# Gram triangles: sets in four 1 MB lots, flips on two row tiles, products two lots behind the flips

## The diff under test

A set is loaded in four lots of 1 MB (32 batches, eight from each quarter of the set). Each transpose takes 64 partitions (a row tile) of a lot's rows, so there are 128 of them to a set, and successive ones alternate between the upper and the lower row tile, which write to different banks. A lot's flips fill four banks in two steps; ScalarE empties three banks and VectorE one. The products of a lot come after the flips of the lot two further on. A set is stored half a set later than before. The hints and the parts that they point to are gone; the loop of TensorE has branches for the last set and waits on counts held in registers.

```diff
SETS = B // P
-    HALVES = 2
-    LOT = HALF // HALVES
-    FLIPS = LOT * F // P
-    LOTS = HALVES * QUADS
+    STEPS = 4
+    LOT = HALF // STEPS
+    FLIPS = QUADS * LOT * F // P
+    LOTS = SETS * STEPS
     BANK = 512
-    PER_BANK = BANK // P
+    TILES = 2
+    TILE = P // TILES
+    PER_BANK = BANK // TILE
+    FLIP_BANKS = FLIPS // PER_BANK * TILES
+    assert FLIP_BANKS == 4 and LOT * F == BANK and SETS % 2 == 0
...
-    x_lots = x.rearrange("(s q e b) f d -> s e q (b f) d", q=QUADS, e=HALVES, b=LOT)\
-              .rearrange("s e q (p j) d -> s e q p j d", j=FLIPS)
+    x_lots = x.rearrange("(s q k b) f d -> s k q (b f) d", q=QUADS, k=STEPS, b=LOT)\
+              .rearrange("s k q (p j) d -> s k q p j d", j=FLIPS)
...
-        x_rows = sb("x_rows", [P, LOTS, FLIPS, D])
-        x_flipped = sb("x_flipped", [P, HALVES, QUADS, LOT * F])
+        x_rows = sb("x_rows", [P, STEPS, FLIPS, D])
+        x_flipped = sb("x_flipped", [P, STEPS, QUADS * LOT * F])
...
-        flip_ps = ps("flip_ps", [P, RING * BANK])
-        wide_ps = ps("wide_ps", [P, LOT * F])
-        narrow_ps = ps("narrow_ps", [P, HALVES, LOT * HALF])
+        flip_ps = ps("flip_ps", [P, FLIP_BANKS * BANK])
+        wide_ps = ps("wide_ps", [P, 2, BANK])
+        narrow_ps = ps("narrow_ps", [P, 2, BANK])
...
+        def flips_of(k, n):
+            h, i = n // TILES, n % TILES
+            rows = x_flipped[:, k].rearrange("d (i p h j) -> d i h p j", i=TILES, p=TILE, j=PER_BANK)
+            flips = flip_ps[:, :].rearrange("d (n j p) -> d n p j", j=PER_BANK, p=TILE)
...
+            for n in range(STEPS):
+                load(n)
             for n in range(LOTS):
-                load(n)
-            for n in range(SETS * LOTS):
-                s, e, q = n // LOTS, n // QUADS % HALVES, n % QUADS
-                if n + LOTS < SETS * LOTS:
-                    sp.wait_ge(flip_in_psum, (n + 1) * BANKS)
-                    load(n + LOTS)
-                elif n % LOTS < BEYOND:
-                    sp.wait_ge(flip_in_psum, (n + 1) * BANKS)
-                    sp.dma_start(x_rows[:, n % LOTS, 0, :], x_lots[s, e, q][:, 0, :]).then_inc(x_loaded[n % LOTS], 16)
-                if n % LOTS == LOTS - 1 and s >= 1:
-                    store_set(s - 1)
+                if n + STEPS < LOTS:
+                    sp.wait_ge(flip_in_psum, (n + 1) * TILES)
+                    load(n + STEPS)
+                if n % STEPS == 1 and n >= 2 * STEPS:
+                    store_set(n // STEPS - 2)
+            store_set(SETS - 2)
...
+            def flip(k, h):
+                for j in range(h * PER_BANK, (h + 1) * PER_BANK):
+                    for i in range(TILES):
+                        rows = slice(i * TILE, (i + 1) * TILE)
+                        at = (h * TILES + i) * BANK + j % PER_BANK * TILE
+                        t = pe.transpose(flip_ps[:, at:at + TILE], x_rows[rows, k, j, :], ident[rows, rows])
+                t.then_inc(flip_in_psum, 1)
+            def flip_first(k, loaded, before, count):
+                pe.wait_ge(x_loaded[k], SET)
+                pe.wait_ge(first_two_out[before], count)
+                pe.wait_ge(x_loaded[k], loaded)
+                flip(k, 0)
...
+            def all_out(k, count):
...
+                    pe.wait_ge(third_out[k], count)
+                    pe.wait_ge(fourth_out[k], count)
...
-            def hint_in_first(s):
-                with pe.If(s == 0):
-                    pe.reg_mov(never, 0)
-                    at = pe.mark_branch_hint_location()
-                return at
-            def never_to(part, hint):
-                here = f"short_of_{part}"
-                pe.br_ne(never, 0, on_true=part, on_false=here).branch_hint(hint)
-                nc.switch_bb(here)
...
+            for k in range(AHEAD):
+                pe.wait_ge(x_loaded[k], SET)
+                if k >= 1:
+                    pe.wait_ge(first_two_out[k - 1], SET)
+                flip(k, 0)
+                if k >= 1:
+                    all_out(k - 1, None)
+                flip(k, 1)
             with pe.Fori(0, SETS) as s:
-                turn = nc.cur_bb
-                hint = hint_in_first(s)
-                flip_lots(s, range(1, 3))
-                never_to("second_part", hint)
...
+                count = nc.snap((s + 1) * SET, engines=[pe.engine])
+                following = nc.snap((s + 2) * SET, engines=[pe.engine])
+                for k in range(STEPS - AHEAD):
+                    flip_first(k + AHEAD, count, k + AHEAD - 1, count)
+                    all_out(k + AHEAD - 1, count)
+                    flip(k + AHEAD, 1)
+                    products(k)
+                for k in range(STEPS - AHEAD, STEPS):
+                    l = k + AHEAD - STEPS
+                    before, out_count = (l - 1, following) if l >= 1 else (STEPS - 1, count)
+                    if l == 0:
+                        with pe.If(s != SETS - 1):
+                            flip_first(l, following, before, out_count)
+                        all_out(before, out_count)
+                        with pe.If(s != SETS - 1):
+                            flip(l, 1)
+                    else:
+                        with pe.If(s != SETS - 1):
+                            flip_first(l, following, before, out_count)
+                            all_out(before, out_count)
+                            flip(l, 1)
+                        with pe.If(s == SETS - 1):
+                            pe.wait_ge(wide_moved, LOTS - 2)
+                    products(k)
...
+            def flip_out(s, k):
+                lot = s * STEPS + k
+                act.wait_ge(flip_in_psum, lot * TILES + 1)
+                k = k % STEPS
+                act.activation(*flips_of(k, 0), ACT.Copy)
+                act.activation(*flips_of(k, 1), ACT.Copy).then_inc(first_two_out[k], SET)
+                act.wait_ge(flip_in_psum, lot * TILES + 2)
+                act.activation(*flips_of(k, 2), ACT.Copy).then_inc(third_out[k], SET)
...
+                flip_out(s, 0 + AHEAD)
+                if before:
+                    rows_out(p, of, range(0, 5))
+                wide_out(s, parity, 0)
+                if before:
+                    corner_out(p, of, 0)
+                flip_out(s, 1 + AHEAD)
+                if before:
+                    corner_out(p, of, 1)
+                wide_out(s, parity, 1)
+                if before:
+                    rows_out(p, of, range(5, 11))
+                if not last(s):
+                    flip_out(s, 2 + AHEAD)
+                if before:
+                    rows_out(p, of, range(11, 16))
+                wide_out(s, parity, 2)
+                if before:
+                    squares(p, of, range(0, 5))
+                if not last(s):
+                    flip_out(s, 3 + AHEAD)
+                if before:
+                    squares(p, of, range(5, 10))
+                wide_out(s, parity, 3)
+                if before:
+                    squares(p, of, range(10, 16))
```

More of the change, by code:

```diff
@@ L60, in build_gram_triangle @@
         ident = sb("ident", [P, P])
-        flip_ps = ps("flip_ps", [P, RING * BANK])
-        wide_ps = ps("wide_ps", [P, LOT * F])
-        narrow_ps = ps("narrow_ps", [P, HALVES, LOT * HALF])
+        flip_ps = ps("flip_ps", [P, FLIP_BANKS * BANK])
+        wide_ps = ps("wide_ps", [P, 2, BANK])
+        narrow_ps = ps("narrow_ps", [P, 2, BANK])
         zeroed = sem("zeroed")
         ident_ready = sem("ident_ready")
-        x_loaded = [sem(f"x_loaded{i}") for i in range(LOTS)]
+        SET = 16
+        x_loaded = [sem(f"x_loaded{k}") for k in range(STEPS)]
+        first_two_out = [sem(f"first_two_out{k}") for k in range(STEPS)]
+        third_out = [sem(f"third_out{k}") for k in range(STEPS)]
+        fourth_out = [sem(f"fourth_out{k}") for k in range(STEPS)]
         flip_in_psum = sem("flip_in_psum")
-        flip_by_act = sem("flip_by_act")
-        flip_by_dve = sem("flip_by_dve")
         wide_in_psum = sem("wide_in_psum")
@@ L99, in last @@
             return isinstance(s, int) and s == SETS - 1
[L101 to L107, removed]
+        AHEAD = 2
         SQUARES = HALF // 2
@@ L113, in build_gram_triangle, with wide_of @@
         LAST_PARTS = len(LAST_ROWS)
[L115 to L126, removed]
+        def flips_of(k, n):
+            h, i = n // TILES, n % TILES
+            rows = x_flipped[:, k].rearrange("d (i p h j) -> d i h p j", i=TILES, p=TILE, j=PER_BANK)
+            flips = flip_ps[:, :].rearrange("d (n j p) -> d n p j", j=PER_BANK, p=TILE)
+            return rows[:, i, h], flips[:, n]
+        def wide_of(parity, k, cols=slice(0, WIDE)):
+            products = wide_ps[:, k % 2].rearrange("r (b c) -> r c b", c=F)
+            at = k * LOT
+            return columns[parity][:, NARROW + cols.start:NARROW + cols.stop, at:at + LOT], products[:, cols, :]
         def packed(parity, c):
@@ L155, in load @@
             def load(n):
```

(146 more changed lines are left out.)

## The computation

```python
gram = jnp.einsum('bfd,bgd->bfg', dense_features, dense_features)   # (2048, 64, 128) -> (2048, 64, 64)
return gram[:, _IU, _JU]                                            # triu_indices(64, k=1) -> (2048, 2016)
```

## Where the time went without the edit

| | before |
|---|---|
| time, median of three runs (lowest to highest) | 231.84 us (231.29 to 232.5) |
| the profiled execution's own time, and its span | 231.86 us, 229.9 us |
| TensorE matmul busy | 211.1 us (92%) |
| VectorE busy | 174.0 us (76%) |
| ScalarE busy | 122.9 us (53%) |
| GpSimd busy | 67.0 us (29%) |
| load and store queue, share of 16 DMA engines | 91.7%, 83.44 MB |
| chain that ended last, by engine | PE 87%, DMA 5%, issue 3%, DVE 2% |
| mean granted clock of TensorE | 0.982 |

### Profiler output for the unedited kernel

One profiled execution on the slowest core, in us unless ns is written; L12 is line 12 of the kernel. 1 busy time (PEld: TensorE's weight loads), 2 busy tenths in 40 slices (PEclk: granted clock), 3 DMA queues, 4 the chain that ended last, 5 costly groups with the idle time before them and its releaser, 6 DMA issues.

```text
span 229.9 us, 20911 instructions
## 1 busy us (share of the span) xinstructions
PE 211.1 (92%) x9224; PEld 206.9 (90%) x9224; DVE 174.0 (76%) x674; ACT 122.9 (53%) x243; POOL 67.0 (29%) x485
## 2 busy tenths in 40 slices
PE   2973699999999999999999999999999999999960
PEld 2963699999999999999999999999999999999950
DVE  0221298897969798897969797887969797988974
ACT  2650193746648192746548292846557391937441
POOL 1000015070604225070705224060706133160720
PEclk9997999999999999999999999999999999999995
DMA  6999069999999999999999999999999999999044
GB/s 240 416 411 386 18 189 407 408 377 398 406 416 403 411 413 413 408 398 394 414 419 406 408 409 413 411 411 387 415 421 402 409 402 406 404 411 356 12 180 180
DMA packets 21324, 83.83 MB, mean 365 GB/s; under 512 B 2368, under 2 KB 2880, under 8 KB 21312
## 3 DMA queue, kind: packets, MB, share of 16 engines
q1 hardware_dynamic: 21168, 83.44, 91.7%
q10 hardware_dynamic: 144, 0.25, 0.3%
HBM read 67.17 MB, written 16.52 MB: 364 GB/s over the span
## 4 chain that ended last, share of the span: by engine, by line
PE 87%; DMA 5%; issue 3%; DVE 2%; SPq 1%; DVEq 0%
PE flip_ps L206 47%; PE wide_ps L224 26%; PE narrow_ps L230 14%; DMA x_rows<-x_dram 5%; DVE triangles L377 2%; SPq L157 1%; DVE corner L388 0%; DVE columns L363 0%; DVEq L45 0%; DVE triangles L401 0%; DVE corner L386 0%; DVEq L409 0%
## 5 line engine op out<-in xcount | busy, mean ns | idle before, releaser
L206 PE MATMUL flip_ps<-ident,x_rows 128*128 128x128 f32 x1032 | 119.6, 277 | 5.5 <-DMA x_rows<-x_dram 5.5
L206 PEld LDWEIGHTS flip_ps<-ident,x_rows 128*128 128x128 f32 x1032 | 115.1, 143 | 6.6 <-issue 4.2
L146 POOL COPY triangles<-corner 128x7 f32<-128x7 f32 (+30 forms) x479 | 66.3, 197 | 156.9 <-DVE corner L388 156.9
L311 ACT ACTIVATE x_flipped<-flip_ps 128x512 f32<-128x512 f32 x192 | 101.4, 599 | 15.0 <-PE flip_ps L206 14.9
L230 PE MATMUL narrow_ps<-x_flipped 128*32 128x31 f32 x4096 | 91.6, 194 | 5.4 <-issue 5.4
L230 PEld LDWEIGHTS narrow_ps<-x_flipped 128*32 128x32 f32 x4096 | 90.4, 111 | 5.6 <-issue 5.6
L224 PE MATMUL wide_ps<-x_flipped 128*32 128x63 f32 x4096 | 92.6, 222 | 0.0
L224 PEld LDWEIGHTS wide_ps<-x_flipped 128*32 128x32 f32 x4096 | 86.9, 113 | 2.7 <-issue 2.7
L377 DVE STREAM_TRANSPOSE triangles<-columns 128x64 f32<-128x64 f32 x496 | 73.8, 209 | 2.3
L365 DVE COPY columns<-wide_ps 128x504 f32<-128x504 f32 x63 | 43.0, 682 | 31.8 <-PE wide_ps L224 30.2
L320 ACT ACTIVATE columns<-narrow_ps 128x496 f32<-128x496 f32 x32 | 18.7, 585 | 85.3 <-PE narrow_ps L230 85.3
(11 more groups left out here) (5 smaller groups left out, 0.5 us busy)
## 6 DMA issues: line engine op xcount, KB each, us to landing
x_rows<-x_dram SPq DMA_DIRECT2D x128, 512.0 KB, 7.3
out_dram<-triangles SPq DMA_DIRECT2D x15, 1008.0 KB, 8.4
out_dram<-triangles SPq DMA_DIRECT2D x1, 444.0 KB, 2.5
out_dram<-triangles ACTq DMA_DIRECT2D x1, 248.0 KB, 2.1
out_dram<-triangles SPq DMA_DIRECT2D x1, 174.0 KB, 2.5
out_dram<-triangles SPq DMA_DIRECT2D x1, 142.0 KB, 2.5
x_rows<-x_dram SPq DMA_DIRECT2D x1, 64.0 KB, 5.7
```

What stands on the lines that cost most here:

```text
L146: m = pool.tensor_copy(*packed(parity, c))
L206: t = pe.transpose(flip_ps[:, at:at + P], x_rows[:, n // BANKS, j, :], ident[:, :])
L311: act.activation(*flips_of(n), ACT.Copy).then_inc(flip_by_act, 1)
```

## Forecast, written ahead of the run

TensorE and DMA nearly tied before; transfers would set the pace. Start at about 2.4 us, 197 us of transfers, then 5, 9 and 3 us: 216.5 us of span, plus 2 us outside, 218.5 us, range 212 to 229.

## Timing with the edit

The kernel now needs 199.0% more time.

| | before | after |
|---|---|---|
| time, median | 231.94 us (231.29 to 232.5) | 693.16 us (691.98 to 695.68) |
| span of the profiled execution | 229.9 us | 691.6 us |
| TensorE matmul busy | 211.1 us (92%) | 285.6 us (41%) |
| VectorE busy | 174.0 us (76%) | 173.2 us (25%) |
| load and store queue, share of 16 DMA engines | 91.7%, 83.44 MB | 28.9%, 83.37 MB |

The changed kernel takes 2.990 times as long, 95% interval 2.979 to 3.002. It moves nearly the same bytes, VectorE is busy for the same time, and every engine is idle most of the time.

A forecast was written before the change was run, and what follows sets the result against it.

The forecast's parts named there:

- The sum: Whole kernel: transfers begin at about 2.4 us, take 197 us, then 5, 9 and 3 us of ending: 216.5 us of span.
- 80.5 MB of loads and early stores take 197 us at 409 GB/s: Main stretch of transfers, from about 2.4 us: the changed loads were taken to run at 409 GB/s, 197 us.
- chance of 0.13 for slower: Whole kernel: chance given to a slower result, beside 0.83 for faster and 0.04 for within 0.5%.
- The way to slower that was named: TensorE's flips: half transposes take turns, each costing a full one; flips 14.3 us, a set 20 us, about 335 us in all.
- 3.6 to 5 us that were forecast: TensorE's flips of a set: 7.14 us before, expected to fall to this if alternating row tiles overlap.
- Weight loads: TensorE's flips: expected to hold the overlap of row tiles back, to some 5 us a set instead of 3.6 us.
- The gain at the ends: Start and end: some 7 us of dry loads avoided; one or two lots, not a set's products, after the last load.
- mostly covered by four buffered lots: First turn of TensorE's loop: without hints, code stalls as it did for 5.4 us, now mostly hidden by buffered lots.
- some 7 us, up to 30 us: Start of the kernel before: loads ran dry between 24 and 30 us and partly in the stretch before, some 7 us together.
- 199.4: Start of the ending: transfers begin at about 2.4 us and take 197 us, then the last flips and two products follow.
- 17: Ending after the transfers: flips and two products 5 us, triangles 9 us, last stores 3 us.
- 9.3 to 10.7 us that were forecast: Steady stretch: TensorE's time for a set after the change, under the 12.8 us that the set's transfers need.

## Afterwards

### Why the prediction was wrong

The prediction was 218.5 us, within 212 to 229; the kernel took 693.16 us.

**The main cause.** The 1 MB load has an outermost dimension of four (the quarters of a set) and is carried by four of the 16 DMA engines. Between stores the trace shows a share of 0.25 at 106 GB/s, with four packets under way at a time, where the kernel before had 1.02 at 409 GB/s. With only the order of two dimensions turned, so that 32 pieces stand outermost, the changed kernel took 241.29 us; it is called the mended kernel below. With only the source order of its loads turned to four groups outermost (its rows change places), the kernel before took 698.38 us. With eight groups outermost, loads of 1 MB (of consecutive batches) ran at some 210 to 216 GB/s between stores. The Trainium skill states the rule ("DMA: Bandwidth & Descriptors", section "Why a DMA increments its semaphore by 16 and not by 1"): the number of engines is the largest up to 16 that divides the slowest dimension of both sides. The shares with four, eight, 32 and 128 outermost (0.25, 0.5, and about 1 for the last two) agree with it.

**The step that failed.** The sum let "80.5 MB of loads and early stores take 197 us at 409 GB/s": it took a rate read from the loads of before and applied it to a load of another shape. The same bytes at the rate of four engines: 67.1 MB of loads and a quarter of the 16.5 MB of stores are 71.2 MB, at 106 GB/s 672 us. With some 20 us at the ends that is the measured time. The diff had the evidence, in the order of the dimensions, and the prediction counted only bytes. Its chance of 0.13 for slower rested on another mechanism, which follows.

**The way to slower that was named.** The prediction's strongest way to slower was that half transposes take turns and each costs as much as a full one: 335 us. They do not: in the mended kernel the 32 of a lot take 1.22 us, 76 ns a pair against 112 ns for one full transpose (7.14 us for 64). A set's flips need 4.9 us, at the upper end of the 3.6 to 5 us that were forecast. Weight loads, which the prediction gave as what would hold them back, were not tested.

**The gain at the ends.** The prediction expected to gain time at the start, where the loads ran dry, and at the end. The mended kernel was still 3.7% slower than before, where the sum had 216.5 us of span and the trace shows 240.3. The forecast had stalls for code in the first turn "mostly covered by four buffered lots". They were not: TensorE stalled 7.9 us between 14 and 45 us, and the transfers carried 5.0 MB from 18 to 40 us where 409 GB/s is 9.0 MB, a loss of 9.7 us. Before, 18 to 36 us carried 3.7 MB of 7.4, a loss of 9.0 us. The forecast had counted some 7 us, up to 30 us; the stretch after it was thin as well:

```profile
30.00:36.00 6.00, 6.00 (x87) 5.83 (x87) 5.58 (x22) 5.48 (x11) 2.42 (x18) 1.00 0.87 276
```

So the dry stretch was thinned and lengthened, not removed. From 120 to 215 us the transfers moved 369 to 382 GB/s with a share of 0.97 to 0.99, 8 us more than at 409. The median load packet of 8 KB still took 309 ns, but from 120 to 200 us one in ten took over 410 ns, where from 80 to 120 us one in ten took over 318; why is open. The flips of the last two lots began at 219.96 us, where the sum had 199.4, and from there to the end took 20.3 us and not 17. That code stalls caused the early loss is read from the trace, where they and the fetches of code lie in the same stretch; no run took them away.

**What was right.** A set asks less of TensorE, and the transfers set the pace. With a mended load TensorE is busy 32 to 34 us of 40 from 80 to 200 us, beside DMA engines at a share of 0.97 to 1.01. From one lot's flips to the next it needs 2.71 us where it does not wait, 10.8 us a set, just over the 9.3 to 10.7 us that were forecast. This buys nothing, as the prediction also said, since the transfers needed 12.8 us a set before.

### What to carry to other kernels

Read the dimensions of a transfer, not only its bytes and the size of its pieces: put a multiple of 16 outermost (32 and 128 did it here), and look for a share of 4/16 or 8/16 in the profile with nothing else busy. When a transfer is split to mend that, let each part reach all over the partitions, and not one block of 32. And a rate read from one transfer is no rate for another shape until that shape has been measured.

### What the runs showed of the hardware that was not expected

Four transfers a lot, each into 32 neighbouring partitions, kept all engines full (share 1.01) and moved 219 GB/s, or 247 GB/s with stores between; the same sizes into every fourth partition moved 395 GB/s with stores between. A packet of 8 KB took 607 ns in the first case and 309 ns in the second, in the median. The Trainium skill ("SBUF — State Buffer", section "Door 1: The DMA port swizzle") gives 16 ports, of which 32 neighbouring partitions reach eight, and about 27.2 GB/s for each; by that page eight would give 218 GB/s, and the 219 agrees. A full share thus does not say that the engines move what they can.

With eight groups outermost the first 60 us ran at 111 GB/s, at the same share of about 0.5 as later. The rate then rose, to 207 GB/s between 80 and 90 us, before the first store was issued at 90.83 us; so stores did not end the slow stretch. With four groups the changed kernel began in the same way, for a shorter time (share, GB/s at the end of each line):

```profile
2.00:8.00 6.00, 0.00 (x0) 0.00 (x0) 0.00 (x0) 0.02 (x1) 0.00 (x0) 1.00 0.25 66
16.00:30.00 14.00, 3.94 (x64) 3.60 (x64) 1.38 (x2) 3.15 (x6) 0.00 (x0) 1.00 0.25 106
```

By the port map in the same section of the Trainium skill ("SBUF — State Buffer"), eight engines that start in step at every sixteenth partition would meet on four ports; at its 27.2 GB/s a port that is an estimate of 109 GB/s, near the 111 measured. Four engines at every 32nd partition would meet on two, an estimate of 54 GB/s by the same figure, where 66 was measured. Whether engines in step are the reason was not tried.

A full TensorE transpose took 112 ns, a pair of half ones on two row tiles 76 ns: about two thirds, not a half. One half transpose alone was not measured.
